# Graph layer with a top-half feed-forward: the first group's masked rows made on ScalarE, and the selection's constants moved ahead of the first node turn

## The diff under test

For group 0, parts 0 and 1 of `aggregate` leave VectorE. ScalarE writes the six masked rows of each of the four tiles with 24 activations for the sum (`graw[0]` times `kSel` into `graw[1]`) and 24 for the maximum (`graw[0]` times `kSel` plus `unkept` into `kept`), each of 128x96. `unkept` is the minimum of `mSel` and 0, one small VectorE operation after chunk 43. ScalarE waits for the gathered rows, and for the chunks that last used the buffers. VectorE waits for all 48 and goes on with part 2. GpSimd's gathers of group 1 into `graw[1]` now wait until part 2 of group 0 has read it. The selection's constants are made before turn 0, behind the low parts of group 0, where before they were made between turn 0 and turn 1.

```diff
--- before.py
+++ after.py
@@ -217,6 +217,7 @@
             endrow = nc.alloc_sbuf_tensor_at("endrow", [P, GT * P], f32, offset=o_x2)
             leads = nc.alloc_sbuf_tensor_at("leads", [P, GT * P], f32, offset=o_x2 + GT * P * 4)
             carry = nc.alloc_sbuf_tensor_at("carry", [P, 2 * EF + 1], f32, offset=at[0])
+            unkept = nc.alloc_sbuf_tensor_at("unkept", [P, GT, 6], f32, offset=at[0] + 800)
             prod = wb("prod", [P, NF])
             yr = wb("yr", [P, GT, YROW])
             assert at[0] <= o_small
@@ -696,6 +697,7 @@
                 gather_scan(0, GT, P, s_g0s)
                 nc.gpsimd.indirect_dma_start(out=fix[:, :], out_offset=None, in_=scan_d,
                                              in_offset=bass.IndirectOffsetOnAxis(ap=fixi[:, 0:1], axis=0)).then_inc(s_fix, 16)
+                pool.wait_ge(s_as, 2)
                 early(1, s_ga[1])
 
                 pool.wait_ge(s_fixo, 2)
@@ -1042,6 +1044,7 @@
                         step(nc.vector.tensor_copy(k2s[0][:, :], iScan[:, 0:GT]))
                         for t in range(GT):
                             step(nc.vector.tensor_scalar(endrow[:, t * P:(t + 1) * P], ident[:, :], k2s[0][:, t:t + 1], None, ALU.mult), False)
+                        step(nc.vector.tensor_scalar(unkept[:, :, :], mSel[:, 0:GT, :], 0.0, None, ALU.min), False)
                         step(nc.vector.memset(carry[:, 2 * EF:2 * EF + 1], 1.0))
                         dve.sem_inc(s_lead, 1)
                     if c == 46:
@@ -1074,9 +1077,7 @@
                         msel, ksel = (s_[r, cols, :].rearrange("p t (i o) -> p t i o", o=1).broadcast_to([rows, nt, 6, EF]) for s_ in (mSel, kSel))
                         each = lambda s_: s_[r, cols].rearrange("p (t o) -> p t o", o=1)
                         if part == 0:
-                            if isinstance(g, int) and g == 0:
-                                dve.wait_ge(s_g0r, 32 * GT)
-                            elif isinstance(g, int) and g == 1:
+                            if isinstance(g, int) and g == 1:
                                 dve.wait_ge(s_ga[1], 32 * GT)
                             else:
                                 dve.wait_ge(s_ga[e], (h - 1) * (48 * GT) + 32 * GT * e + 48 * nt)
@@ -1090,7 +1091,8 @@
                         elif part == 2:
                             nc.vector.tensor_tensor(kept[r, ts, 0:3, :], kept[r, ts, 0:3, :], kept[r, ts, 3:6, :], ALU.max).then_inc(s_am, 1)
                             dve.wait_ge(s_as, as0 + 1)
-                            nc.vector.tensor_tensor(graw[e][r, ts, 1:4, :], graw[e][r, ts, 1:4, :], graw[e][r, ts, 4:7, :], ALU.add).then_inc(s_as, 1)
+                            rows_ = graw[1 if isinstance(g, int) and g == 0 else e]
+                            nc.vector.tensor_tensor(graw[e][r, ts, 1:4, :], rows_[r, ts, 1:4, :], rows_[r, ts, 4:7, :], ALU.add).then_inc(s_as, 1)
                         elif part == 3:
                             if isinstance(g, int) and g <= 1:
                                 dve.wait_ge(s_g0s, (g + 1) * 16 * GT)
@@ -1231,8 +1233,10 @@
                     for h in range(2):
                         step(nc.vector.tensor_scalar(carry[:, h * EF:(h + 1) * EF], psR[:, h * P:h * P + EF], fixs[:, 0:1], None, ALU.mult), h == 1)
                     dve.sem_inc(s_lead, 1)
-                    for part in range(3):
-                        aggregate(0, 0, 0, part)
+                    dve.wait_ge(s_at, 6 + KF + 12 * GT)
+                    dve.sem_inc(s_am, 1)
+                    dve.sem_inc(s_as, 1)
+                    aggregate(0, 0, 0, 2)
                     carries()
                     dve.wait_ge(s_wlo, LOWS + 4)
                     nc.vector.memset(yr[:, :, NF:YROW], 0.0).then_inc(s_u, 1)
@@ -1242,6 +1246,7 @@
                     repair()
                     for t in range(GT):
                         aggregates_low(0, t)
+                    selection_constants()
 
                     def turn(g, e, h):
                         nxt = not isinstance(g, int) or g < GROUPS
@@ -1268,9 +1273,8 @@
                             if t + 2 < after:
                                 aggregates_low(g + 1, t + 2)
                         variances(g)
-                    turn(0, 0, 0)
-                    selection_constants()
-                    turn(1, 1, 0)
+                    for g in range(2):
+                        turn(g, g, 0)
                     with dve.Fori(1, 5) as h:
                         for e in range(2):
                             turn(h * 2 + e, e, h)
@@ -1735,6 +1739,24 @@
                         act.dma_start(xTr[e][:, :, :], xT_d[e:e + 1, :, :, :].rearrange("o p c n -> p (o c) n")).then_inc(s_ld[e], 16)
                     for to, src in ((bg[e], base_d), (tg[e], att_d)):
                         act.dma_start(to[:, :, :], src[e * GT * P:(e + 1) * GT * P, :].rearrange("(t p) f -> p t f", p=P)).then_inc(s_lb[e], 16)
+
+                def masked_rows():
+
+                    act.wait_ge(s_lead, 1)
+                    act.wait_ge(s_g0r, 32 * GT)
+                    act.wait_ge(s_sum, 47 * TQ + 1)
+                    act.wait_ge(s_max, 47 * TQ + 1)
+                    for t in range(GT):
+                        for i in range(6):
+                            nc.scalar.activation(graw[1][:, t, 1 + i, :], graw[0][:, t, 1 + i, :], ACT.Copy,
+                                                 scale=kSel[:, t, i:i + 1]).then_inc(s_at, 1)
+                    act.wait_ge(s_sum, 48 * TQ + 1)
+                    act.wait_ge(s_max, 48 * TQ + 1)
+                    for t in range(GT):
+                        for i in range(6):
+                            nc.scalar.activation(kept[:, t, i, :], graw[0][:, t, 1 + i, :], ACT.Identity, bias=unkept[:, t, i:i + 1],
+                                                 scale=kSel[:, t, i:i + 1]).then_inc(s_at, 1)
+                masked_rows()
 
                 def node_stage():
                     nc.scalar.copy(tailT[3 * TAIL:3 * TAIL + 2, :].rearrange("o (t p) -> o t p", p=P),
```

## The program it belongs to

```python
def _L0_gnn_ref(x, edge_attr, u, W1, b1, W2, b2, edge_index, batch):
    col = edge_index[1]
    n = x.shape[0]
    out1 = jax.ops.segment_sum(edge_attr, col, num_segments=n)
    cnt = jax.ops.segment_sum(jnp.ones((edge_attr.shape[0], 1), edge_attr.dtype), col, num_segments=n)
    out2 = jax.ops.segment_max(edge_attr, col, num_segments=n)
    out2 = jnp.where(cnt > 0, out2, jnp.zeros_like(out2))
    out3 = out1 / jnp.maximum(cnt, 1.0)
    h = jnp.concatenate([x, out1, out2, out3, u[batch]], axis=1)
    h = jax.nn.relu(h @ W1 + b1) @ W2 + b2
    return h + x
...
# reference(): 6250 nodes x 256, 200000 edges x 96, sorted by destination
xn = _layernorm(x, axis=-1)
x = x + _L0_gnn_ref(xn, ...) + _L0_mix_ref(xn[None], ...)[0]
# _L0_ffn_ref: the nodes with the 3124 largest of x @ wr + br pass a GELU network and are added back
x = x + _L0_ffn_ref(_layernorm(x, axis=-1)[None], ...)[0]
```

## Where the time went without the edit

| what | value |
|---|---|
| time, median of 3 runs | 1195.58 us (1194.18 to 1197.38) |
| time of the profiled execution | 1192.87 us |
| its span | 1191.1 us |
| TensorE busy | 1013.4 us (85%) |
| VectorE busy | 1015.4 us (85%) |
| ScalarE busy | 485.9 us (41%) |
| GpSimd busy | 463.7 us (39%) |

### Its profile

One profiled execution on the slowest core, in us unless ns is written; L12 is line 12 of the kernel. 1 busy time (PEld: TensorE's weight loads), 2 busy tenths in 40 slices (PEclk: granted clock), 3 DMA queues, 4 the chain that ended last, 5 costly groups with the idle time before them and its releaser, 6 DMA issues.

```text
span 1191.1 us, 15847 instructions
## 1 busy us (share of the span) xinstructions
PE 1013.4 (85%) x4571; PEld 761.4 (64%) x4571; DVE 1015.4 (85%) x2425; ACT 485.9 (41%) x1439; POOL 463.7 (39%) x344
## 2 busy tenths in 40 slices
PE   3287989999987578078999999999999995899996
PEld 1154546655544455057788888888888982488886
DVE  6899999999999999976988899888897757576674
ACT  3557657778742144011322333223332333243241
POOL 0088840888400000386654446544453000223331
PEclk9699989999996789579999999999999996599999
DMA  9899999999988999622433334333243131111110
GB/s 319 312 319 373 349 362 359 347 367 371 335 308 315 413 403 386 236 83 70 147 126 124 113 111 155 123 127 130 85 138 106 54 111 27 37 36 41 45 43 20
DMA packets 95983, 236.02 MB, mean 198 GB/s; under 512 B 13121, under 2 KB 68710, under 8 KB 89650
## 3 DMA queue, kind: packets, MB, share of 16 engines
q1 hardware_dynamic: 50450, 157.00, 35.3%
q10 hardware_dynamic: 31248, 44.71, 10.6%
q0 software_dynamic: 14224, 33.61, 10.1%
HBM read 154.72 MB, written 80.55 MB: 198 GB/s over the span
## 4 chain that ended last, share of the span: by engine, by line
PE 46%; DVE 5%; POOL 1%; issue 1%; DMA 0%; ACT 0%; DVEq 0%; POOLq 0%
PE psR L67 5%; PE psC L67 5%; PE psQ L56 4%; PE psQ L57 4%; PE psQ L58 4%; PE psKx L56 4%; PE psKx L57 4%; PE psKx L58 4%; PE psR L68 3%; PE psC L68 2%; PE psT L2098 1%; PE psQ L2119 1%; PE psKx L2119 1%; PE psR L66 1%; PE psC L66 1%
## 5 line engine op out<-in xcount | busy, mean ns | idle before, releaser
L467 POOL DMA_INDIRECT graw<-in_edge_attr,ic x98 | 137.6, 1404 | 75.8 <-DVE ob L991 40.6
L988 DVE SCALAR_TENSOR_TENSOR ob<-ob,mQ,mx 128x96 f32<-128x96 f32 x392 | 122.9, 314 | 4.4
L991 DVE SCALAR_TENSOR_TENSOR ob<-ob,kQ,xb 128x96 f32<-128x96 f32 x392 | 122.6, 313 | 0.1
L670 POOL DMA_INDIRECT near<-ends_d,blki x49 | 87.7, 1790 | 72.0 <-DVEq L896 57.3
L670 POOL DMA_INDIRECT near<-in_dst,rowi x49 | 87.8, 1792 | 59.7 <-DVEq L905 45.1
L1767 ACT ACTIVATE hT_hi<-psQ 128x512 fp32r<-128x512 f32 (+2 forms) x52 | 29.8, 573 | 183.7 <-PE psQ L2119 183.7
L1907 PE MATMUL psQ<-Wqk,xT 128*128 128x512 f32 (+1 forms) x196 | 95.5, 611 | 0.0
L976 DVE TENSOR_TENSOR xb<-xb 128x1536 f32<-128x1536 f32 x49 | 86.1, 1758 | 1.7
L974 DVE TENSOR_TENSOR mx<-xb 128x1536 f32<-128x1536 f32 x49 | 85.7, 1748 | 1.2 <-DVE carry L1045 0.2
L493 POOL DMA_INDIRECT grow<-scan_d,ic x49 | 60.8, 1241 | 30.9 <-DMA scan_d<-ob 16.1
L67 PE MATMUL psR<-W2w,hT_hi 128*128 128x512 f32 x175 | 65.7, 411 | 3.9 <-DVE x L1154 3.9
(11 more groups left out here) (518 smaller groups left out, 3239.1 us busy)
## 6 DMA issues: line engine op xcount, KB each, us to landing
xb<-in_edge_attr SPq DMA_DIRECT2D x49, 1536.0 KB, 10.2
scan_d<-ob SPq DMA_DIRECT2D x49, 768.0 KB, 6.2
yrow_d<-yr SPq DMA_DIRECT2D x48, 132.0 KB
xg<-in_x ACTq DMA_DIRECT2D x12, 512.0 KB, 12.3
xT_d<-xT ACTq DMA_DIRECT2D x12, 512.0 KB, 8.2
base_d<-dcur ACTq DMA_DIRECT2D x12, 512.0 KB
qT_d<-qT ACTq DMA_DIRECT2D x12, 512.0 KB, 9.3
out_x<-xres SPq DMA_DIRECT2D x48, 128.0 KB
```

The source lines that it names most:

```text
L467: nc.gpsimd.indirect_dma_start(out=to.rearrange("p i f -> p (i f)"), out_offset=None, in_=raw_v, in_offset=bass.IndirectOffsetOnAxis(ap=ic ...
L670: nc.gpsimd.indirect_dma_start(out=near[:, t, :], out_offset=None, in_=table, in_offset=bass.IndirectOffsetOnAxis(ap=rows[:, t:t + 1], axi ...
L988: nc.vector.scalar_tensor_tensor(o[:, q, 0:EF], prev[:, 0:EF], mQ[:, bass.ds(c * TQ + q, 1)], mx[:, q, 0, :], ALU.min, ALU.max).then_inc(s ...
L991: nc.vector.scalar_tensor_tensor(o[:, q, EF:AGG], prev[:, EF:AGG], kQ[:, bass.ds(c * TQ + q, 1)], X[:, q, 0, :], ALU.mult, ALU.add).then_i ...
```

## Timing with the edit

The edit saved 0.50% of the run time.

The changed kernel took 1189.12 us (median of 5 runs, 1187.36 to 1190.63) where the kernel before took 1194.47 us in the same comparison: a ratio of 0.9950, 95% interval 0.9934 to 0.9966 (the two medians divided give 0.9955). The forecast was 1190.8 us.

What follows compares the result with a forecast made beforehand. Limits: GpSimd's queue until turn 0's results, then VectorE until about 596 us, TensorE close behind. Masks' 2.5 us plus constants' 2.3 us gave 4.8, so 1195.6 - 4.8 = 1190.8 us, between 1187.5 and 1194.5.

Steps and rivals of the forecast that it cites:

- GpSimd's queue: From the last chunk to turn 0's results: without VectorE's masks, queue and sum come about 2.5 us earlier, three quarters of 3.5.
- The constants: Between turns 0 and 1: moving some 4.5 us of work wins about 2.3 us, bounded by TensorE's 2.35 us idle.
- ScalarE's rows: In ScalarE's 39 us idle: 48 masked rows at 0.25 to 0.35 us each, 12 to 17 us, done near 508 us.
- Before anything urgent: ScalarE's 48 masked rows, begun about 494 us, would end near 508 us, before any urgent work.
- The slow case of the forecast: ScalarE's rows take 0.5 us each, end at 518 us; part 2 starts about 4 us later; 1197.5 us; slower: chance 0.05.
- The constants' new place: Before turn 0: waits for GpSimd's iotas near 527 us, delays first low part 2 to 3 us, absorbed by TensorE's result buffers.

## Afterwards

### Why the forecast was right, and where two of its steps missed

**The main cause.** The time fell by 5.35 us (1194.47 to 1189.12 us), and by the traces the constants' move is the larger part: 3.48 us lie behind turn 0's first sum, where VectorE no longer makes the selection's constants (some 4.5 us of small operations) between turns 0 and 1, in the one stretch where it set the pace. With the constants moved alone that stretch shrank by 3.25 us (75.51 to 72.26), with the masks moved alone it kept its length (75.40). The 0.2 us left over passed before turn 1 began: TensorE came back from its wait for the sum at half clock, and four pairs of output matmuls ran so instead of five. Another 1.39 us lie ahead of that sum, in GpSimd's queue, and come from the masks: 1.42 us with the masks moved alone. By the traces the constants alone gave 2.16 us in all and the masks alone 1.53, so 1.2 of the 4.87 us came only with both: alone, the constants lost 1.09 us ahead of the sum. Timed, the constants alone gave 2.3 us (ratio 0.9982) and the masks alone 3.0 us (0.9973). These intervals overlap, so the ranking rests on single traces; why the masks alone timed 3.0 us where their trace shows 1.5 is open.

**GpSimd's queue, forecast 2.5 us earlier at the sum: over-sized, it was 1.39 us.** The step itself was right where it was argued: the first two scan gathers fell from 3.12 and 2.29 us to 0.94 us each, and when the queue came to its scatter into `scan_d` it was 2.70 us ahead (17.42 us behind its first gather, 20.12 us before). What failed is that this lead was carried unchanged to the sum, where 1.39 us of it were left. It was not lost beside the two masks of group 1, which stayed on VectorE at nearly the same place (531.48 us, 531.13 before). They stretched the changed queue at other instructions (the index copy took 2.55 us, the next two gathers 3.06 and 1.53 us) and the queue before at its own (two scan gathers of 2.66 and 2.76 us, the copy 1.09 us), by nearly the same sum: behind them, at the third edge gather of group 2, the lead was still 2.64 us (540.09 us and 542.54 us, counted from each scatter 15.95 and 15.89). It was lost behind that: 0.3 us at the fourth edge gather (1.23 us, 0.95 before), and 0.97 us at the second scan gather of group 2, which took 1.91 us (0.95 before) since it started at 549.22 us, inside VectorE's subtraction into `xTs_lo` (549.09 us, 1.22 us long). Before, that subtraction fell between the starts of two gathers:

```profile
550.12 0.95 POOL L493 DMA_INDIRECT grow<-scan_d,ic  x1 [0.30 <-issue]
551.38 0.95 POOL L493 DMA_INDIRECT grow<-scan_d,ic  x1 [0.30 <-issue]
```

```profile
550.15 1.23 DVE L1138 TENSOR_TENSOR xTs_lo<-xTr,xTs_hi 128x1024 fp32r<-128x1024 f32 x1
```

From the scatter to the sum's read the queue took 31.90 us, where it had taken 30.59. With the constants or the masks moved alone the gather that started inside the subtraction took 1.67 and 1.65 us; no run moved the subtraction itself. The 0.8 us between the 3.5 us won at the first two gathers and the 2.70 us at the scatter went to the fourth scan gather of group 0, 1.80 us (0.96 before) beside part 2 of the aggregation. That group 1's masks cost the queue some 5 us is shown by leaving them out: copy and gathers took 0.20, 0.98 and 1.54 us and the sum started 4.9 us earlier. The kernel before pays that too.

The slow pieces are those that start inside VectorE operations with two SBUF inputs. The Trainium skill ("GPSIMD Engine Reference", section 1, Specifications) says that GpSimd's SBUF interfaces are shared with VectorE and contended by such instructions; the traces agree, and set the price at up to 2.1 us for one gather (0.95 to 3.06 us) and 2.35 us for a copy of 12 columns (0.20 to 2.55 us). The price follows from the start: the held gathers ended 0.8 us behind the end of the VectorE operation in which they had started (551.13 behind 550.31 us in the changed kernel, 534.49 behind 533.68 in the one before), and the copy 0.05 us behind it (534.08 behind 534.03). A gather that started within 0.04 us of the operation's start kept its 0.95 us: the one at 550.12 us above, and one at 507.84 us beside part 2 (507.80 us, 1.43 us long) in the kernel with two plain copies in place of ScalarE's rows.

**The constants, forecast 2.3 us: under-sized, it was 3.5 us.** The bound was TensorE's idle time between 566 and 596 us, 2.35 us. That window was cut by hand and holds only part of what was won. It has 1.68 us of idle time before the transposes at 591.38 us and 0.53 us of the 0.76 us before those of the third tile, which started at 596.23 us, behind its end. Short waits between matmuls count as busy time in it: the last two matmuls of tile 0 in turn 1 stood 0.42 and 0.23 us behind the ones before them (594.43, 594.85, 595.08), in the changed kernel 0.12 and 0.12 us (591.13, 591.25, 591.37). And 0.2 us passed before turn 1, at the clock. Counted from the sum's read, the changed kernel is 0.20 us ahead at the last matmul of turn 0's second tile, 2.04 us at the transposes, 2.51 us at the last matmul of tile 0 in turn 1 and 3.46 us at that of tile 1. The two misses, 1.1 us too much and 1.2 us too little, cancel in the sum; that the 4.8 us forecast and the 4.87 us of the trace agree so well is luck.

**ScalarE's rows, forecast 12 to 17 us and done near 508 us: 15.1 us, done at 509.9.** VectorE waited 3.8 us for them. "Before anything urgent" held: with two plain copies in their place, done at 499.2 us, the kernel took 1190.13 us, no faster than with the 48 rows (ratio 0.9954 against 0.9950). The margin was small: with the masks moved alone ScalarE was done at 510.8 us, and GpSimd's first gather of group 1, which needs part 2, came 0.72 us behind the piece before it, where 0.30 us is usual. The slow case of the forecast, ScalarE at 0.5 us a row and 1197.5 us in all, did not come about (its own terms, 4 us lost and 2.3 won, add up to 1197.3): a row with a scale took 0.27 us, one with scale and bias 0.36 us. The Trainium skill ("ScalarE: Activation LUTs", section "What ACT_TABLE_LOAD costs") gives 186 ns and 0.833 ns a column, 93 ns more for each per-partition operand and an overlap of 93 ns back to back; by my estimate from that page 24 rows of each kind take 6.4 and 8.6 us, and the trace has 6.48 and 8.69.

**The constants' new place, forecast free: it was, but only with the masks gone.** They waited 0.5 us for GpSimd's iotas and held turn 0's first low part until 530.87 us, 24.15 us behind the queue's first gather where it is 23.11 us with the masks moved alone: 1.0 us later, forecast 2 to 3. The read of the sum kept its place (49.32 us behind that gather with them, 49.29 without). With the masks still on VectorE the iotas came later, VectorE waited 2.5 us, and the sum was read 1.09 us later than before.

### What to carry to other kernels

A lead in one engine's queue is worth what is left of it at the next point where others wait for it: follow it past every operation that shares a port or an order with another engine, since a queue that runs ahead meets other pieces of the other engine's work. Compare the lead at several points before naming the piece that took it. Small serial operations belong where their engine waits for another one anyway; check that their own inputs are there by then, or they bring the wait along. And bound a gain between two events that both traces have, not by the idle time in a window with round ends.

### What the runs showed beyond this

The contention works both ways. VectorE's subtraction into `xTs_lo` (128x1024, two SBUF inputs) took 1.22 us alone and 4.84 and 5.44 us when it started next to GpSimd's `bg + tg` (two operations, some 4.7 us together). In both cases an earlier sum bought little, since VectorE came out of that operation only 1.1 us after GpSimd was through.

The same meeting was part of why VectorE set the pace in turn 1 of the kernel before:

```profile
585.09 3.27 DVE L1102 TENSOR_TENSOR graw<-graw 128x384 f32<-128x384 f32 x1
```

```profile
585.53 2.41 POOL L739 TENSOR_TENSOR bg<-bg,tg 128x1024 f32<-128x1024 f32 x1
```

That addition takes 0.55 us elsewhere. So 2.7 us of VectorE's stretch ahead of TensorE's two waits (1.68 and 0.76 us) came from GpSimd's sum for turn 1; moving the constants was one way to shorten the stretch, and moving that sum, which no run tried, would be another. In the changed kernel the sum met a multiplication instead (2.43 us, otherwise 0.41), and TensorE no longer waited.

A wait can cost more than its length. In the changed kernel TensorE sat idle for 3.77 us before its first output matmul behind the sum, and came back at the lower of its two levels (1.2 GHz; the granted clock from 556.97 to 559.70 us was 0.50): pairs of output matmuls (512 and 256 columns) stood 0.64 us apart, and from about 560.1 us, at 2.4 GHz, 0.35 us. In the kernel with two plain copies it had 1.68 us of idle time there, and the granted clock of the stretch was 1.00 where it had been 0.91. Rows of the changed kernel and of the one with two copies:

```profile
548.00:566.00 18.00, 14.23 (x73) 12.07 (x73) 8.93 (x25) 1.91 (x5) 10.25 (x8) 0.91 0.12 33
```

```profile
548.00:566.00 18.00, 16.32 (x93) 13.89 (x92) 14.90 (x29) 3.58 (x10) 8.21 (x7) 1.00 0.09 26
```

That is why the stretch behind the sum was 1.3 us shorter there (70.72 us against 72.03), at the same total time: the 1.3 us are there by the last matmul of turn 0's first tile (3.60 us behind the sum's read against 4.92).
